# Last causal attention: one bias product for both heads, values in two 64-wide tiles, denominators summed on GpSimd

## The chip, the cores and the metric

The kernel runs on the 8 cores of one Trainium2 chip. Each core computes the whole network up to the last attention for one batch element (four cores share an element and repeat each other's work), and from there on only its own quarter of the queries. The time is that of the slowest core, in microseconds (us), from a median of runs.

## The reference, cut to what matters

Eight layers follow each other: a Mamba-like block, a two-layer transformer with local attention, a causal attention of one head, the transformer again, a rotary attention, a linear layer with sign weights, a causal attention of 16 heads with a relative bias, and the linear layer again. The change is in the attention of 16 heads (and in the semaphores of the linear layer):

```python
bias = rel_table[clip(pos_k - pos_q + 16, 0, 32)]        # one value per head and distance
q = einsum('btc,hcd->bhtd', x, Wq)                       # H = 16 heads, D = 64, C = 128
...
scores = einsum('bhtd,bhsd->bhts', q, k) / 8 + bias
scores = where(causal, scores, -inf)
w = softmax(scores)
out = einsum('bhts,bhsd->bhtd', w, v)
return out.reshape(...) @ Wp + bp
```

T is 1024, and a core has 256 of the queries (every fourth).

## The kernel before, in words

The program has five instruction queues, one for each engine and SyncE, written out by hand. A gate between two stages lets nobody go on until the four computing engines have drained. The stages are `mamba, tf, single, tf, rope, linear, multi, linear_own`. `multi` and `single` are of one class, `Causal`; `single` has one head and all queries, `multi` has `own` true, eight pairs of heads (`np` = 8, `nh` = 2) and 256 queries (`qw` = 256).

Within `multi` a pair n of heads has eight steps s. Step s takes one block of 128 keys, from the last block to the first, so that 32, 64, ... up to 256 of the queries see it. In a step:

- TensorE (`scores`) multiplies keys by queries, for each head (L1429, float32). Of the queries nearest to the block (36, or 32 in step 0) it adds, for each head, two bfloat16 products with the bias and the mask, high and low part (L1437). Both heads' scores stand in one bank of PSUM, 256 columns each.
- ScalarE (`exps`, L1542) takes the exponential of both heads into `pt`, one of three buffers.
- TensorE (`attend`, L1453), one step later, multiplies the values `vc` by `pt`. The tile `vc` has 128 columns a head: 64 of values and 64 of ones, so that the product gives the weighted values on 64 partitions and the sum of the weights, 64 times, on the others. Head 0 and head 1 use different column halves of the bank.
- Between these, TensorE prepares the next pair: queries (L1383, step 0), keys (L1388, steps 0 and 1), values (L1394, steps 1 and 2), rows of scores for the row maxima in steps 3 to 5 (L1406 and L1409, bfloat16), and the turn of the maxima in step 6 (L1416).
- VectorE casts queries and keys to bfloat16 (L1622, L1623), takes the maximum of each row piece (L1630, six a pair, then L1633 and L1635). ScalarE copies the turned maxima (L1532) and SyncE sends them by two DMAs (L1339) into a row of `qm`; the scores of the next pair wait for these (`mneg_loaded`).
- In step 2 ScalarE inverts the previous pair's denominators with two logarithms on 64 partitions (L1552) and an exponential (L1556), and VectorE multiplies (L1642, twice). After the last pair, L1494 projects.

GpSimd has no part in the pairs. Its presets are split: `prepare_pool` (L1345 to L1354) runs during the `linear` stage, the rest (L1359, L1362) at the start of `multi`. In the `linear` stage VectorE first makes signs of the weights (L1709, L1711), then the layernorm's product (L203), for which ScalarE computes the inverse deviation (L198), and then it scales and clips TensorE's product (L1715, L1718, L1721). `Transformer` has an attention whose values are products of 128 rows by 64 columns (L928), and `Rope` one of 128 by 32 (L1928).

Of the kernel before, what the change touches and what calls it, by code (L numbers as in the profile page):

```python
# [21 lines left out]
P = 128  # L22
B, S = 1, 1024
GW = 512
# [61 lines left out]
def build(nc, ins, out):  # L86
    ctx = ExitStack()
    with ctx:
# [1161 lines left out]
        class Causal:  # L1250
# [7 lines left out]
            def __init__(self, name, npairs, nh, nqueries, scale):  # L1258
# [8 lines left out]
                rw = self.reach  # L1267
                nr = nh * self.qt
                (self.kk, self.qm, self.kb, self.qb, self.vc, self.oT, self.w, self.wp, self.pt,
# [3 lines left out]
                     ("qb", [P, 2, nh, nqueries], BF16), ("vc", [P, 2, NT, 2, P]), ("oT", [P, npairs, nqueries]),  # L1273
                     ("w", [P, 3, npairs * P]), ("wp", [P, npairs, P]), ("pt", [P, 3, GW]),
# [6 lines left out]
                self.call = LN_CALLS[name]  # L1281
                self.npreset = 6 + nh + (nh == 1)
# [6 lines left out]
                if self.own:  # L1289
                    (self.tab_loaded, self.vrow_set, self.wrow_set, self.vrow_stored, self.bmf_loaded, self.own_done,  # L1290
                     self.bm_ready) = [sem(name + "_" + k) for k in (
                         "tab_loaded vrow_set wrow_set vrow_stored bmf_loaded own_done bm_ready").split()]
                self.x, self.normed = (xq[:, :], nq[:, :]) if self.own else (xT[:, 0, :], nT[:, 0, :])
# [48 lines left out]
            def prepare_pool(self, p):  # L1342
# [11 lines left out]
                p.memset(self.vc[:, :, :, :, :], 1.0).then_inc(self.preset, 1)  # L1354

            def pool(self, p):
# [9 lines left out]
                p.wait_ge(self.preset, 1 + self.npreset)  # L1366

            def pe(self, pe):
# [50 lines left out]
                def scores(n, s):  # L1419
# [7 lines left out]
                    for h in range(nh):  # L1427
# [4 lines left out]
                        if lo < hi:  # L1432
                            near = bank[e % 2][:, c0 + lo - q0:c0 + hi - q0]
                            d = lo - j * self.first
                            if self.own:
                                for part in range(2):
                                    mm = pe.matmul(near, self.cmask[:, 2, :], self.bm[:, part, nh * n + h, d:d + hi - lo],  # L1437
                                                   start=False, stop=part == 1, skip_group_check=True)
                            else:
                                mm = pe.matmul(near, identb[:, :], self.cmask[:, 1, d:d + hi - lo],  # L1440
                                               start=False, stop=True, skip_group_check=True)
                    mm.then_inc(self.score_ready, 1)

                def attend(n, s):
# [4 lines left out]
                    if first and u >= 2:  # L1449
                        pe.wait_ge(self.o_done, 1 + nh * (u - 1))  # L1450
                    base = unit * GW
                    for h in range(nh):
                        mm = pe.matmul(bank[4 + u % 2][:, self.head_cols(h, q0 - base, q1 - base)],  # L1453
                                       self.vc[:, n % 2, j, h, :], self.pt[:, e % 3, h * self.qw:h * self.qw + q1 - q0],
                                       start=first and h == 0, stop=s == self.last_step[unit] and h == nh - 1,
                                       skip_group_check=True)
                    mm.then_inc(self.pv_ready, 1)

# [32 lines left out]
                pe.wait_ge(self.o_done, 1 + nh * self.units * self.np)  # L1491
# [6 lines left out]
            def act(self, a):  # L1498
# [22 lines left out]
                def values(n, g):  # L1521
                    a.wait_ge(self.preset, 1 + 6)
                    bk = piece(n, self.gq + NG + g)
                    v4 = self.vc[:, n % 2, 4 * g:4 * g + 4, :, :].rearrange("p t h (x d) -> p t (h x) d", d=DH)
# [10 lines left out]
                def exps(n, s):  # L1535
# [6 lines left out]
                    a.activation(heads(self.pt[:, e % 3, :]), heads(bank[e % 2]), ACT.Exp, scale=self.scale)\  # L1542
                        .then_inc(self.exp_done, 1)

                def inverse(u):
                    n, unit = u // self.units, u % self.units
                    a.wait_ge(self.pv_ready, 1 + ns * n + self.last_step[unit] + 1)
                    if u >= 2:
                        a.wait_ge(self.o_done, 1 + nh * (u - 1))
# [51 lines left out]
            def dve(self, v):  # L1601
# [35 lines left out]
                def output(u):  # L1637
                    n, unit = u // self.units, u % self.units
# [677 lines left out]
```

## Time and profile before

| what | value |
|---|---|
| median of 3 runs | 1134.17 us (1133.15 to 1135.43) |
| the profiled execution, time | 1132.36 us |
| the profiled execution, span of its slowest core (5) | 1130.6 us |
| spans of the other cores | 1119.5 to 1130.4 us |
| TensorE busy | 942.5 us (83%) |
| VectorE, ScalarE, GpSimd busy | 609.8, 569.7, 124.6 us |
| mean granted TensorE clock of core 5 | 0.937 |

The span is measured from the first to the last instruction of a core; the time has 1.8 us around it. Busy times are of all stages together and say nothing on one stage. The stage `multi` runs from 948.35 us to some 1121 us of the span. TensorE's printed durations overlap, since its products are pipelined: what a product costs is read from the start of one to the start of the next.

### The profile page before, as it was taken

The numbers are of one execution on the slowest core, as the hardware profiler recorded it, in microseconds if no ns is written. First come the engines' busy times: TensorE is split into PE (matmuls) and PEld (weight loads), VectorE is DVE, ScalarE is ACT, GpSimd is POOL, SyncE is SP. The second block draws the span as 40 slices with busy tenths as digits, with TensorE's granted clock in tenths as the row PEclk, the third lists the DMA queues.
The fourth block names the chain that finished last, engine by engine and source line by source line (L and its number), as shares of the span: only waits on it lengthen the run. The fifth ranks groups of instructions, "written<-read, shape, count | busy, mean of one in ns | idle before, by whom it ended". The sixth has DMA issues, their size and how long they took to land. (4 is left out here: it accounts for less than half of the span.)

```text
span 1130.6 us, 14990 instructions; the slowest of 8 cores (1119.5 to 1130.6 us)
## 1 busy us (share of the span) xinstructions
PE 942.5 (83%) x5785; PEld 476.0 (42%) x5785; DVE 609.8 (54%) x901; ACT 569.7 (50%) x809; POOL 124.6 (11%) x101
## 2 busy tenths in 40 slices
PE   5569777698998677789889677999999985799996
PEld 2336443344444233344444333622222222588885
DVE  1668555566655232556656343888888605434341
ACT  2433116677775324666777321076766762345442
POOL 1136844000000400000000030000000005000000
PEclk9889878999999878899999988999999998799999
DMA  6200014232140001331332027400000002200000
GB/s 220 73 1 1 0 36 119 64 88 72 38 95 20 14 1 35 83 82 33 90 83 50 1 82 128 78 1 1 1 1 1 1 1 85 44 1 1 1 1 8
DMA packets 20889, 48.98 MB, mean 43 GB/s; under 512 B 5465, under 2 KB 12049, under 8 KB 19473
## 3 DMA queue, kind: packets, MB, share of 16 engines
q1 hardware_dynamic: 20818, 48.01, 17.5%
q8 instruction: 47, 0.77, 0.3%
q14 instruction: 24, 0.20, 0.1%
HBM read 21.46 MB, written 1.72 MB: 21 GB/s over the span
## 5 line engine op out<-in xcount | busy, mean ns | idle before, releaser
L2055 DVE TENSOR_REDUCE ra_mx<-ps 128x1 f32<-128x512 f32 x256 | 162.1, 685 | 47.7 <-PE ps L1898 47.7
L2000 ACT ACTIVATE ra_pt<-ps 128x1024 f32<-128x1024 f32 x128 | 123.7, 1022 | 42.9 <-PE ps L1915 42.8
L1898 PE MATMUL ps<-ra_ks,ra_qs 72*128 72x512 bf16 x256 | 90.6, 385 | 9.3 <-DMA ra_ks<-parts 8.4
L1143 DVE TENSOR_TENSOR ab<-ps,rot 128x1024 f32<-128x1024 f32 x32 | 39.2, 1225 | 79.3 <-ACT sq L1051 55.4
L1915 PE MATMUL ps<-ra_qs,ra_ks 73*128 73x512 bf16 x256 | 75.6, 380 | 4.7 <-ACT ra_pt L2000 4.5
L882 PE MATMUL ps<-hA,wl 128*128 128x512 f32 x128 | 64.4, 626 | 7.2 <-DVE nT L203 6.5
L1928 PE MATMUL ps<-ra_pt,ra_vc 128*32 128x512 f32 x512 | 68.2, 605 | 0.6 <-ACT ra_pt L2000 0.6
L1065 ACT ACTIVATE pt<-ps 128x1024 f32<-128x1024 f32 x32 | 32.8, 1024 | 52.1 <-PE ps L905 51.7
L1429 PE MATMUL ps<-cm_qm,cm_kk 128*128 128x32 f32 (+7 forms) x256 | 55.5, 327 | 4.0 <-DVE cm_bm L1658 4.0
L1542 ACT ACTIVATE cm_pt<-ps 128x64 f32<-128x64 f32 (+3 forms) x64 | 26.2, 409 | 62.7 <-PE ps L1437 62.6
L968 PE MATMUL ps<-xcf,wl 128*128 128x512 f32 x96 | 47.7, 639 | 7.0 <-DVE xcf L1190 5.7
L1898 PEld LDWEIGHTS ps<-ra_ks,ra_qs 72*128 72x128 bf16 x256 | 21.0, 97 | 72.3 <-DVE ra_mx L2055 36.0
L1453 PE MATMUL ps<-cm_pt,cm_vc 128*128 128x32 f32 (+7 forms) x256 | 50.5, 325 | 0.0
L892 PE MATMUL ps<-sq,headw 64*64 64x512 f32 x256 | 36.6, 643 | 16.4 <-ACT pt L1065 16.4
L1161 DVE SCALAR_TENSOR_TENSOR qk<-ps,ab 128x1024 f32<-128x1024 f32 x32 | 39.2, 1225 | 20.4 <-ACT ps L1060 17.8
L1151 DVE TENSOR_TENSOR ab<-xw,rot 128x1024 f32<-128x1024 f32 x32 | 39.1, 1223 | 19.3 <-DMA xw<-xs 19.2
L1046 ACT ACTIVATE xs<-ps 128x1024 f32<-128x1024 f32 x32 | 32.8, 1024 | 32.1 <-PE ps L882 32.1
L514 ACT ACTIVATE m_ev<-ps 128x512 f32<-128x512 f32 x32 | 19.1, 597 | 56.2 <-PE ps L400 56.2
L1429 PEld LDWEIGHTS ps<-cm_qm,cm_kk 128*128 128x128 f32 x256 | 42.3, 195 | 11.9 <-issue 8.0
L1870 PE MATMUL ps<-ra_wo,ident 128*128 128x256 f32 (+1 forms) x132 | 46.6, 461 | 0.0
L928 PEld LDWEIGHTS ps<-vs,pt 128*64 128x64 f32 x512 | 34.1, 144 | 27.0 <-issue 27.0
L192 ACT ACTIVATE lns<-ps 128x512 f32<-128x512 f32 (+1 forms) x15 | 8.7, 583 | 72.5 <-PE ps L184 72.5
(267 smaller groups left out, 1842.0 us busy)
## 6 DMA issues: line engine op xcount, KB each, us to landing
xw<-xs SPq DMA_DIRECT2D x128, 128.0 KB, 2.3
vs<-va SPq DMA_DIRECT2D x24, 260.0 KB, 3.2
rot<-in_rot SPq DMA_DIRECT2D x2, 2048.0 KB, 15.8
wl<-in_wl SPq DMA_DIRECT2D x2, 1606.5 KB, 15.7
ra_qs<-parts SPq DMA_DIRECT2D x12, 192.0 KB
vs<-va SPq DMA_DIRECT2D x12, 130.0 KB, 3.5
parts<-ra_pc SPq DMA_DIRECT2D x6, 256.0 KB, 2.3
cm_w<-in_cm_w SPq DMA_DIRECT2D x1, 1536.0 KB, 7.6
```

The lines of the kernel that those rows point to most:

```text
L882: mm = pe.matmul(bank[self.PROJ + j], wl[:, self.layer(u), w:w + P], hA[:, self.layer(u), u % NG * GW:(u % NG + 1) * GW], start=True, stop ...
L968: mm = pe.matmul(bank[b + x], wl[:, self.layer(u), w:w + P], xcf[:, :], start=True, stop=True)
L1143: v.tensor_tensor(ab[:, 0, :, :], ps[:, self.PROJ:self.PROJ + 2, :], rotl[l][:, 0, :, g * GW:(g + 1) * GW], ALU.mult).then_inc(self.rot_do ...
L1161: v.scalar_tensor_tensor(qk[:, q:kept + 1:kept - q, :], ps[:, self.NORM:self.NORM + 2, :], 1e12, ab[:, 0, :, :], ALU.min, ALU.mult).then_i ...
L1429: mm = pe.matmul(bank[e % 2][:, c0:c0 + q1 - q0], self.kk[:, n % 2, h, j * P:(j + 1) * P], self.qm[:, n % 2, h, q0:q1], start=h == 0, stop ...
L1453: mm = pe.matmul(bank[4 + u % 2][:, self.head_cols(h, q0 - base, q1 - base)], self.vc[:, n % 2, j, h, :], self.pt[:, e % 3, h * self.qw:h ...
L1870: pe.matmul(bank[6][:, 0:width], ident[:, :], self.wo[:, :, :].rearrange("p u f -> p (u f)")[:, 0:width], start=True, stop=True)
L1898: pe.matmul(bank[b], self.qs[0:self.TERMS, u, h, q0:q0 + P], self.ks[0:self.TERMS, u, h, a * GW:(a + 1) * GW], start=True, stop=True)\
L1915: mm = pe.matmul(bank[h], self.ks[0:self.TERMS + 1, u, h, j * P:(j + 1) * P], self.qs[0:self.TERMS + 1, u, h, half * GW:(half + 1) * GW], ...
L1928: mm = pe.matmul(bank[6][32 * h:32 * h + 32, :], self.vc[:, u, j, h, :], self.pt[:, e % 4, h % 2, :], start=j == 0, stop=j == TB - 1, skip ...
L2000: a.activation(self.pt[:, e % 4, :, :], ps[:, 2 * pair:2 * pair + 2, :], ACT.Exp, scale=float(RD) ** -0.5)\
L2055: v.tensor_reduce(self.mx2[:, z % 2, k:k + 1], bank[self.at("row", r)], AX_X, ALU.max).then_inc(self.max_done, 1)
```

## The change

Three things change in `multi`. The bias products leave the loop over the heads: one product writes the near queries of both heads, through an access pattern of two stretches, so that there are two of these products a step and not four. The values' tile has 64 columns a head and no ones; head 0 writes output partitions 0 to 63 and head 1 partitions 64 to 127, on the same columns of the bank, as two side-by-side tiles of the array. The denominators are summed by GpSimd, which adds each step's `pt` to a tile `acc`; TensorE then multiplies `acc` by a block of ones (`headw`), in step 1 of the next pair, or at the end for the last. `pt` has four buffers, and ScalarE waits also for GpSimd before it overwrites one. The inversion is one logarithm and one exponential on 128 partitions, the output one multiplication. The preset of `vc` to ones falls away for `multi`, and `acc` is cleared instead. So that there are semaphores enough, the two linear stages share theirs.

```diff
-                     ("qb", [P, 2, nh, nqueries], BF16), ("vc", [P, 2, NT, 2, P]), ("oT", [P, npairs, nqueries]),
-                     ("w", [P, 3, npairs * P]), ("wp", [P, npairs, P]), ("pt", [P, 3, GW]),
+                     ("qb", [P, 2, nh, nqueries], BF16), ("vc", [P, 2, NT, 2, DH if self.own else P]), ("oT", [P, npairs, nqueries]),
+                     ("w", [P, 3, npairs * P]), ("wp", [P, npairs, P]), ("pt", [P, self.PT, GW]), ("acc", [P, 2, nh, self.qw] if self.own else [P, 1]),
...
-                p.memset(self.vc[:, :, :, :, :], 1.0).then_inc(self.preset, 1)
+                if self.own:
+                    p.memset(self.acc[:, :, :, :], 0.0).then_inc(self.preset, 1)
+                else:
+                    p.memset(self.vc[:, :, :, :, :], 1.0).then_inc(self.preset, 1)
...
+            def denominators(self, p):
+
+                ns = len(self.steps)
+                for n in range(self.np):
+                    acc = self.acc[:, n % 2, :, :]
+                    if n >= 2:
+                        p.wait_ge(self.den_ready, n - 1)
+                        p.wait_ge(self.acc_done, (ns + 1) * (n - 1) + ns)
+                        p.memset(acc, 0.0).then_inc(self.acc_done, 1)
+                        p.wait_ge(self.acc_done, (ns + 1) * n)
+                    else:
+                        p.drain().then_inc(self.acc_done, 1)
+                    for s, (_, _, q0, q1) in enumerate(self.steps):
+                        e = ns * n + s
+                        p.wait_ge(self.exp_done, 1 + e + 1)
+                        p.wait_ge(self.acc_done, (ns + 1) * n + 1 + s)
+                        pt = self.pt[:, e % self.PT, :].rearrange("p (h q) -> p h q", h=self.nh)[:, :, 0:q1 - q0]
+                        p.tensor_tensor(acc[:, :, q0:q1], acc[:, :, q0:q1], pt, ALU.add).then_inc(self.acc_done, 1)
...
-                        if lo < hi:
-                            near = bank[e % 2][:, c0 + lo - q0:c0 + hi - q0]
-                            d = lo - j * self.first
-                            if self.own:
-                                for part in range(2):
-                                    mm = pe.matmul(near, self.cmask[:, 2, :], self.bm[:, part, nh * n + h, d:d + hi - lo],
-                                                   start=False, stop=part == 1, skip_group_check=True)
+                    if lo < hi:
+                        near = bank[e % 2][:, 0:nh * self.qw].rearrange("p (h q) -> p h q", h=nh)[:, :, lo - q0:hi - q0]
+                        d = lo - j * self.first
+                        if self.own:
+                            for part in range(2):
+                                mm = pe.matmul(near, self.cmask[:, 2, :], self.bm[:, part, nh * n:nh * (n + 1), d:d + hi - lo],
+                                               start=False, stop=part == 1, skip_group_check=True)
...
+                    if self.own:
+                        for h in range(nh):
+                            mm = pe.matmul(bank[4 + u % 2][self.rows[h], q0:q1], self.vc[:, n % 2, j, h, :],
+                                           self.pt[:, e % self.PT, h * self.qw:h * self.qw + q1 - q0],
+                                           start=first, stop=s == ns - 1, skip_group_check=True)
+                        mm.then_inc(self.pv_ready, 1)
+                        return
...
+                def denominator(n):
+                    pe.wait_ge(self.acc_done, (ns + 1) * (n + 1))
+                    for h in range(nh):
+                        mm = pe.matmul(bank[4 + n % 2][self.rows[h], self.qw:2 * self.qw], headw[:, :],
+                                       self.acc[:, n % 2, h, :], start=False, stop=True, skip_group_check=True)
+                    mm.then_inc(self.den_ready, 1)
...
                         if s >= 1:
                             attend(n, s - 1)
+                        if self.own and n >= 1 and s == 1:
+                            denominator(n - 1)
...
                     attend(n, ns - 1)
+                if self.own:
+                    denominator(self.np - 1)
...
-                    if e >= 3:
-                        a.wait_ge(self.pv_ready, 1 + e - 2)
+                    if e >= self.PT:
+                        a.wait_ge(self.pv_ready, 1 + e - self.PT + 1)
+                        if self.own:
+                            a.wait_ge(self.acc_done, (ns + 1) * ((e - self.PT) // ns) + 1 + (e - self.PT) % ns + 1)
...
+                    if self.own:
+                        a.wait_ge(self.den_ready, n + 1)
+                        a.activation(self.rd[:, u % 2, 0:self.qw], bank[4 + u % 2][:, self.qw:2 * self.qw], ACT.Ln)\
+                            .then_inc(self.rd_done, 1)
...
+                    if self.own:
+                        v.wait_ge(self.rd_done, 1 + 2 * (u + 1))
+                        v.tensor_tensor(self.oT[:, n, :], bank[4 + u % 2][:, 0:self.qw], self.rd[:, u % 2, 0:self.qw], ALU.mult)\
+                            .then_inc(self.o_done, 1)
+                        return
...
-                self.loaded, self.signed = sem(name + "_loaded"), sem(name + "_signed")
+                self.sems = earlier.sems if earlier else [plain_sem(name + "_" + k) for k in
+                                                          "loaded signed ready scaled clipped".split()]
```

## Rows read from the trace of the kernel before

**Rows 1.** Window: busy us (count) of PE, PEld, DVE, ACT, POOL; clock, DMA, GB/s

```profile
1048.30:1065.80 17.50, 17.50 (x131) 14.26 (x130) 6.82 (x14) 8.67 (x20) 0.00 (x0) 1.00 0.01 1
```

**Rows 2.** TensorE's timeline of one pair: start us, us, line, shapes, count

```profile
1050.88 0.30 PE L1429 MATMUL ps<-cm_qm,cm_kk 128*128 128x32 f32 x2
1051.02 0.20 PE L1437 MATMUL ps<-cm_bm,cm_cmask 128*128 128x32 bf16 x2
1051.08 0.39 PE L1429 MATMUL ps<-cm_qm,cm_kk 128*128 128x32 f32 x2
...
1051.87 1.02 PE L1388 MATMUL ps<-nT,cm_w 128*128 128x512 f32 x2
1052.73 0.33 PE L1429 MATMUL ps<-cm_qm,cm_kk 128*128 128x64 f32 x2
...
1053.25 0.61 PE L1453 MATMUL ps<-cm_pt,cm_vc 128*128 128x32 f32 x4
1053.70 1.10 PE L1388 MATMUL ps<-nT,cm_w 128*128 128x512 f32 x2
...
1058.67 0.38 PE L1406 MATMUL ps<-cm_kb,cm_qb 128*128 128x512 bf16 x1
...
1065.33 0.22 PE L1416 MATMUL ps<-identb,cm_negm 128*4 128x128 bf16 x1
...
1066.07 0.68 PE L1429 MATMUL ps<-cm_qm,cm_kk 128*128 128x256 f32 x2
1066.58 0.20 PE L1437 MATMUL ps<-cm_bm,cm_cmask 128*128 128x36 bf16 x2
1066.63 1.97 PE L1453 MATMUL ps<-cm_pt,cm_vc 128*128 128x224 f32 x8
1068.44 0.30 PE L1429 MATMUL ps<-cm_qm,cm_kk 128*128 128x32 f32 x2
```

**Rows 3.** TensorE's timeline, 64-wide tiles in the Transformer stage

```profile
303.80 0.27 PE L928 MATMUL ps<-vs,pt 128*64 128x65 f32 x1
303.81 0.27 PE L928 MATMUL ps<-va,pt 128*64 128x65 f32 x1
303.91 0.22 PE L928 MATMUL ps<-vs,pt 128*64 128x65 f32 x1
...
304.73 0.22 PE L928 MATMUL ps<-vs,pt 128*64 128x65 f32 x1
...
304.89 1.12 PE L975 MATMUL ps<-uh,wl 128*128 128x512 f32 x2
```

**Rows 4.** TensorE's timeline, 32-wide tiles in the Rope stage

```profile
741.49 0.38 PE L1898 MATMUL ps<-ra_ks,ra_qs 72*128 72x512 bf16 x1
741.80 1.06 PE L1928 MATMUL ps<-ra_pt,ra_vc 128*32 128x512 f32 x8
```

**Rows 5.** Groups by line, GpSimd's additions and products: count, busy us, mean ns

```profile
L536 POOL TENSOR_TENSOR m_zs<-m_zs,m_ee 128x256 f32<-128x256 f32 x8 | 5.6, 725 | 7.1 <-DVE m_ee L666 7.1
L526 POOL TENSOR_TENSOR m_xe<-m_ea,m_dtx 128x512 f32<-128x512 f32 x4 | 5.1, 1270 | 52.9 <-ACT m_ea L471 37.9 <-PE ps L356 8.6 <-DVE m_dtx L603 6.4
```

**Rows 6.** Timeline of the other engines, linear stage and one pair

```profile
938.62 3.51 POOL L1354 MEMSET cm_vc<- 128x4096 f32 x1
938.73 3.49 DVE L1709 TENSOR_SCALAR sl_w<-sl_w 128x128 f32<-128x128 f32 x1 [4.42 <-DMA sl_vec<-in_sl_v]
...
939.68 0.63 ACT L198 ACTIVATE lns<-lns 128x512 f32<-128x512 f32 x1
...
942.39 1.28 DVE L203 TENSOR_TENSOR nT<-ps,lns 128x512 f32<-128x512 f32 x2
...
1057.25 0.69 DVE L1623 CAST cm_kb<-cm_kk 64x1024 bf16<-64x1024 f32 x1
...
1065.87 1.16 SPq L1339 DMA_DIRECT2D cm_qm<-cm_mt  x2
```

**Rows 7.** DMA issues of the last stages: KB each, median us to landing

```profile
sq_vec<-in_sl_v SPq DMA_DIRECT2D x1, 1.0 KB, 1.8
```

More of the change, by code:

```diff
@@ L1267, in __init__ @@
                 rw = self.reach
+                self.PT = 4 if self.own else 3
                 nr = nh * self.qt
-                (self.kk, self.qm, self.kb, self.qb, self.vc, self.oT, self.w, self.wp, self.pt,
+                (self.kk, self.qm, self.kb, self.qb, self.vc, self.oT, self.w, self.wp, self.pt, self.acc,
                  self.rd, self.mx2, self.mx, self.negm, self.mt, self.cmask, self.rmask, self.bm,
@@ L1431, in scores @@
                                        skip_group_check=True)
[L1432 to L1441 removed]
+                    if lo < hi:
[5 more added lines that the diff above has]
+                                               start=False, stop=part == 1, skip_group_check=True)
+                        else:
+                            mm = pe.matmul(bank[e % 2][:, lo - q0:hi - q0], identb[:, :], self.cmask[:, 1, d:d + hi - lo],
+                                           start=False, stop=True, skip_group_check=True)
                     mm.then_inc(self.score_ready, 1)
@@ L1548, in inverse @@
                     if u >= 2:
-                        a.wait_ge(self.o_done, 1 + nh * (u - 1))
+                        a.wait_ge(self.o_done, 1 + self.outs * (u - 1))
+                    if self.own:
+                        a.wait_ge(self.den_ready, n + 1)
+                        a.activation(self.rd[:, u % 2, 0:self.qw], bank[4 + u % 2][:, self.qw:2 * self.qw], ACT.Ln)\
+                            .then_inc(self.rd_done, 1)
+                        a.wait_ge(self.rd_done, 1 + 2 * u + 1)
+                        a.activation(self.rd[:, u % 2, 0:self.qw], self.rd[:, u % 2, 0:self.qw], ACT.Exp, scale=-1.0)\
+                            .then_inc(self.rd_done, 1)
+                        return
                     for h in range(nh):
@@ L1638, in output @@
                     n, unit = u // self.units, u % self.units
+                    if self.own:
+                        v.wait_ge(self.rd_done, 1 + 2 * (u + 1))
+                        v.tensor_tensor(self.oT[:, n, :], bank[4 + u % 2][:, 0:self.qw], self.rd[:, u % 2, 0:self.qw], ALU.mult)\
+                            .then_inc(self.o_done, 1)
+                        return
                     v.wait_ge(self.rd_done, 1 + (nh + 1) * (u + 1))
@@ L1673, in build, with __init__ @@
         class SignLinear:
-            def __init__(self, name, ln, x, normed, after=None):
+            def __init__(self, name, ln, x, normed, after=None, earlier=None):
                 self.ln, self.ng, self.after = ln, ln.ng, after
@@ L1680, in __init__ @@
                                                  (name + "_t", [P, self.ng, width]))
-                self.loaded, self.signed = sem(name + "_loaded"), sem(name + "_signed")
-                self.ready, self.scaled = sem(name + "_ready"), sem(name + "_scaled")
-                self.clipped = sem(name + "_clipped")
+                self.sems = earlier.sems if earlier else [plain_sem(name + "_" + k) for k in
+                                                          "loaded signed ready scaled clipped".split()]
+                self.loaded, self.signed, self.ready, self.scaled, self.clipped = self.sems
+                self.base, self.loads = (earlier.ng, 32) if earlier else (0, 0)
+                self.signs = 2 if earlier else 0
                 self.call = LN_CALLS["s1"] if ln is ln_x else 0
@@ L1725, in build @@
         linear = SignLinear("sl", ln_x, xT, nT, multi)
-        linear_own = SignLinear("sq", ln_own, xq, nq)
+        linear_own = SignLinear("sq", ln_own, xq, nq, earlier=linear)
         class Rope:
```

25 lines of the change are left out of this document (15 added, 10 removed).

## Prediction

> **What bounds the kernel now.** I looked first at the stages by window. From the first pair of heads to the last, the causal attention "cm" keeps TensorE busy in every microsecond, at a granted clock of 1.00, the upper level of 2.4 GHz, while VectorE and ScalarE are busy well under half of it and GpSimd does nothing [rows 1]. So TensorE's order sets the time there, unless a chain through other engines comes to stand beside it. Next I read TensorE's timeline of one pair, from start to start, because the printed durations overlap: the pair at 1050.88 is followed by the next at 1068.44, so a pair takes 17.56 us [rows 2], eight pairs in all.
>
> Three prices come from those starts. A float32 product is two passes, and two passes of 512 columns take 0.86 us, so a pass costs 0.84 ns a column (0.216 us for 256). A pass has a floor: four passes of 32 columns take 0.45, 0.112 each [rows 2]; the weight load of 128 columns then sets the pace. And two bias products take 0.05 (1051.02 to 1051.08), but the float32 pass behind them must wait for its load: the two passes at 1066.07 last to 1066.58, 0.51 where 0.43 is due. A bias pair thus costs 0.05 in narrow steps and 0.13 to 0.14 from 128 columns up.
>
> Two other chains stand close. The row maxima: rows, VectorE, then the turn of the maxima at 1065.33, where TensorE has already waited some 0.09. From there ScalarE copies and SyncE issues two DMAs from 1065.87 [rows 6], which must have landed before the scores of 1068.44 [rows 2], 3.11 after the turn.
>
> **The bias, both heads in one.** Each step loses one of its two bias pairs; the other has 72 columns for 36, still under 0.04 each. Saved: 0.05, 0.08, 0.11, 0.13 and four times 0.14, so 0.93 us a pair.
>
> **The values.** Before, a step has four passes: 4 x (4 x 0.112 + 0.136 + 0.163 + 0.190 + 0.216) = 4.6 us, and 0.5 more for the first load behind the bias, 5.1 together. After, head 0 writes the upper and head 1 the lower 64 output partitions. The Transformer's products of this very shape (128x64) start two by two, a few ns apart: from 303.91 to 304.73 lie fourteen such rounds of 65 columns, 0.059 each [rows 3]. Rope's four 32-wide tiles likewise get eight passes of 512 columns done in 1.06 [rows 4], where one after the other they would take 3.4. So two heads take two rounds, of 0.058, 0.058, 0.083, 0.107, 0.133, 0.160, 0.190, 0.216: twice 1.0 is 2.0 us.
>
> But the array's shape changes twice in each step. Going in costs 0.09 (a product of 0.216 is followed after 0.31, 741.49 to 741.80 [rows 4]); the second round waits 0.05 for its load (303.80 to 303.91 against 0.059); coming out costs 0.10 (304.73 to 304.89) [rows 3]; and a float32 product behind it pays its own load, about 0.1, three times a pair. Steps 6 and 7 share one visit, so 7 x 0.24 + 0.3 = 2.0. The ones-product adds two rounds of 256 columns in the same shape, 0.43. Sum 4.45 for 5.1: the values save only 0.65. The Trainium skill ("TensorEngine Tiling (Array Packing)", Key Properties) has the rule that speaks against this edit: tiles work in parallel, but changing the tiling mode drains TensorE. By the first half alone the values would save 2.7 a pair; with the second, this case's rows agree, and leave 0.65.
>
> **What of the 1.6 us survives.** Two pieces don't. The last step's exponential (512 columns) is needed by the last values, and already now they start when it ends: the saving in step 6, 0.38, becomes waiting. And the last two row pieces go through VectorE (two reductions, then two small operations) in a time that no edit shortens: what step 6 saves behind them, 0.3, is waited for at the turn. TensorE reaches the turn 0.5 earlier than before and would need 2.6 from there to the next scores. The DMAs now decide: 0.54 from turn to issue, 0.60 to the second issue, and 1.8 to land, if they are like the 1 KB transfer from memory [rows 7], make 2.95. Then a pair gains 0.5 + 0.16 = 0.7; if they land earlier, up to 1.05. I take **0.8**, near the lower end, because the nearest row says 1.8.
>
> **GpSimd.** An addition of 512 columns takes 1.27 (L526), one of 256 takes 0.725 [rows 5]: 0.18 + 2.1 ns a column. A pair's 2304 columns in eight additions need 6.4 us of 16.8, plus a clear of 512 columns of 0.5: no bound. ScalarE now waits for the addition four steps back, some 8 us old. The last addition of a pair ends about 1.4 after its exponential; TensorE's ones-product comes over 2 us behind that, in step 1 of the next pair. Behind the waiting product stand the keys and values of the next pair, so were that cover gone each us would count fully. ScalarE's logarithm becomes one of 128 partitions for two, VectorE's output one for two; neither bounds.
>
> GpSimd and VectorE do meet. The casts end at 1057.94 and TensorE takes up the first row at 1058.67, 0.7 later [rows 2, 6]. In the new order that cover is about 0.3, and the addition of step 2 falls on the casts. If it holds them up by its 0.55, a pair loses 0.27. I keep this for the range.
>
> **A gain outside the loop.** Ahead of the stage, in the linear stage, GpSimd's preset of the values' tile (4096 columns, 3.51 us) runs from 938.62, and VectorE's tiny L1709, started at 938.73, takes 3.49 and ends with it [rows 6]; VectorE's chain to the end of that stage hangs on it. After, this preset has 1024 columns, about 0.9. VectorE's nT at 942.39 then waits only for ScalarE's L198, begun at 939.68 and 0.63 long, and can start at 940.35: **2.0** less. The Trainium skill gives the reason ("SBUF — State Buffer", Who interferes with whom): the two engines share a port pair, and who issues first keeps it for the whole instruction; the trace agrees with its 3.49.
>
> **The ends.** Pair 0 has no ones-product in it: 0.8 + 0.5 = 1.3. Pair 7 prepares nothing, so each visit's cost is paid in full: the bias saves 0.9, the ones-product of pair 6 takes 0.43 back, 0.5 remains. Behind the last exponential now come an addition (1.3) and the ones-product (0.7), for which the second logarithm (0.4), the second output (0.4) and half of the last values (0.4) fall away, and some of the addition lies beside these: 0.5 lost to 0.5 won, I take 0. The other Causal stage has one head and keeps its work. The linear stage's shared semaphores issue nothing.
>
> **Sum.** 6 x 0.8 + 1.3 + 0.5 + 2.0 = 8.6 us. Against the profiled execution's own 1132.36 that is 1123.8. That execution lay 1.8 below the median of the runs, 1134.17; from the median the forecast is **1125.6 us**.
>
> **Rivals.** *As forecast*, 0.7 to 1.05 a pair: 0.58. *The side chain eats most of it*: casts held up by the additions and a landing of 1.8, 0.35 a pair; 6 x 0.35 + 0.8 + 0.4 + 2.0 = 5.3, so 1128.9. For it speaks the 3.49 of L1709; against, that the casts would have to meet the addition every time: 0.20. *Cheaper changes of shape*: if the load is fetched ahead beside the wait, 1.3 a pair and 1.8 in pair 0 give 12, 1122. Against it, the maxima's chain: 0.10. *The linear stage gives nothing*, since something else was late there, and the loop little: 3, 1131 to 1133, no change: 0.07. *Slower*: leaving a narrow step's visit costs not 0.10 but the whole product, whose records last 0.22 for 65 columns, and going in waits for the bias's 0.2. Each visit then costs 0.2 to 0.25 more, seven a pair: 1.6. It decides from 0.15 a visit (8 x 7 x 0.15 = 8.4). Then 1134.17 - 8.6 + 12.8 = 1138.4. Against it: the rows of both other attentions. 0.05.
>
> The range takes the first two, and the near side of the third: 1120.5 to 1130.5. A difference under 0.2% (2.3 us) can't be told from none here. Faster 0.88, same 0.07, slower 0.05.
>
> **What the new profile would show.** Pairs some 16.8 us apart; the products of the two heads starting within 10 ns; L1709 well under 1 us; a gap of 0.3 to 0.4 ahead of the turn; GpSimd busy about 7 us a pair and nobody waiting for it but the last ones-product. I am wrong if the two heads' values don't overlap, if TensorE waits for GpSimd in step 1, or if the scores of a new pair wait for the maxima's DMA by more than 0.3.

## The result, and the profile after

The changed kernel takes 1123.44 us (median, 1121.88 to 1123.98), the kernel before beside it 1133.66 (1131.57 to 1135.43): a ratio of 0.9895, 95% interval 0.9853 to 0.9938. So it is 10.2 us faster; forecast were 8.6, and a median of 1125.6. Of the 2.2 us by which the median lies below that, 0.5 come from the kernel before, whose median was 1134.17 when the forecast was made. Executions in which half of the cores ran at a lower clock are left out of all ratios; where they were many, the median of the undisturbed ones is given and said to be that.

The profiled execution took 1123.98 us, with a span of 1122.2 on core 5. The first view is the window of one pair, from turn to turn; it answers to [rows 1].

```profile
1006.19:1022.91 16.72, 16.31 (x118) 11.37 (x118) 6.82 (x13) 8.31 (x19) 6.80 (x9) 1.00 0.00 1
```

A pair takes 16.72 us where it took 17.56, on every core. GpSimd (the fifth busy time) now works 6.80 us of them; VectorE and ScalarE are as idle as before. TensorE's sum of busy times has fallen below the window: it waits 0.4 us. Its timeline over the same pair shows where (start, duration, line, shapes, count), and answers to [rows 2]:

```profile
1005.72 0.33 PE L1482 MATMUL ps<-cm_pt,cm_vc 128*64 128x192 f32 x2
1006.19 0.22 PE L1444 MATMUL ps<-identb,cm_negm 128*4 128x128 bf16 x1
...
1007.46 0.60 PE L1482 MATMUL ps<-cm_pt,cm_vc 128*64 128x224 f32 x4
1008.22 0.65 PE L1482 MATMUL ps<-cm_pt,cm_vc 128*64 128x256 f32 x4 [0.16 <-ACT cm_pt L1594]
1008.92 0.63 PE L1457 MATMUL ps<-cm_qm,cm_kk 128*128 128x32 f32 x4
...
1011.21 0.23 PE L1465 MATMUL ps<-cm_bm,cm_cmask 128*128 128x72 bf16 x2
1011.37 0.31 PE L1482 MATMUL ps<-cm_pt,cm_vc 128*64 128x32 f32 x4
1011.51 0.63 PE L1497 MATMUL ps<-cm_acc,headw 128*64 128x256 f32 x4
1012.07 1.12 PE L1416 MATMUL ps<-nT,cm_w 128*128 128x512 f32 x2
```

From the turn (L1444) to the next pair's scores (L1457) it is 2.73 us, where it was 3.11 [rows 2]; from there to the next turn 13.99, where it was 14.45. Four values products of 224 columns last 0.60 together, for two heads and two passes each: the heads overlap. The bias products start at 1011.21 and the narrow values 0.16 later, where two wide tiles were 0.06 apart: the entry into the 64-wide form. The values of the last step wait for the exponential. What TensorE's weight loads wait for, over five pairs (sum us, times, longest):

```profile
PEld ps L1482 <- ACT cm_pt L1594: 2.8, 5, 0.6
PEld ps L1457 <- DMA cm_qm<-cm_mt: 2.5, 5, 0.5
...
PEld ps L1444 <- issue: 2.3, 5, 0.5
...
PEld ps L1434 <- DVE cm_kb L1683: 1.2, 5, 0.2
```

Three waits a pair: the last values for ScalarE, the new scores for the maxima's DMA, and the first row product for VectorE's casts. Neither of the last two stood there before. These are waits of the weight loads, which run ahead of the products; the products themselves lose less (0.16, and some 0.12 each by runs 6 and 8). The line L1444 is the gap ahead of the turn, 0.46 a pair. VectorE's timeline has the casts; the second cast of queries takes 0.71 where the first, of the same size, takes 0.28, while GpSimd's addition of step 2 runs (1015.40, 0.59 long):

```profile
1014.52 0.28 DVE L1682 CAST cm_qb<-cm_qm 64x256 bf16<-64x256 f32 x1 [8.47 <-ACT cm_kk L1564]
1014.73 0.68 DVE L1683 CAST cm_kb<-cm_kk 64x1024 bf16<-64x1024 f32 x1
1015.43 0.71 DVE L1682 CAST cm_qb<-cm_qm 64x256 bf16<-64x256 f32 x1
```

The linear stage, GpSimd and VectorE, answers to [rows 6]: the preset is 0.95 long, L1777 (L1709 before) ends with it after 0.90 instead of 3.49, and the layernorm's product starts 1.5 behind it instead of 3.7.

```profile
938.80 0.95 POOL L1359 MEMSET cm_acc<- 128x1024 f32 x1
```

```profile
938.93 0.90 DVE L1777 TENSOR_SCALAR sl_w<-sl_w 128x128 f32<-128x128 f32 x1 [4.45 <-DMA sl_vec<-in_sl_v]
939.86 0.23 DVE L1779 TENSOR_SCALAR sl_w<-sl_w 128x128 f32<-128x128 f32 x1
940.42 0.69 DVE L203 TENSOR_TENSOR nT<-ps,lns 128x512 f32<-128x512 f32 x1 [0.33 <-ACT lns L198]
```

The stretch from the first turn to the second, before and then after (window and its length, busy times of the engines shown, TensorE's alone in the first; the granted clock is the third number from the end):

```profile
971.66:995.10 23.44, 19.47 (x114) 0.71 0.01 3
```

```profile
969.32:989.47 20.15, 15.98 (x99) 11.69 (x100) 10.34 (x18) 7.06 (x16) 3.94 (x6) 0.83 0.01 2
```

It lost 3.3 us, not because of its work alone: the granted clock was 0.71 and is 0.83. Before, it stood at its lower level (1.2 GHz) for 13.7 us there on four cores of eight, 10.2 on one and 6.8 on three; after, for 6.8 on six cores and 10.2 on two. Cores 0 and 4, with 6.8 in both, went from 20.5 to 19.6 and 19.5 us.

Last, the end of the last pair on core 5:

```profile
1101.58 0.60 ACT L1594 ACTIVATE cm_pt<-ps 128x512 f32<-128x512 f32 x1 [1.06 <-PE ps L1465]
...
1102.25 1.26 POOL L1394 TENSOR_TENSOR cm_acc<-cm_acc,cm_pt 128x512 f32<-128x512 f32 x1 [0.53 <-ACT cm_pt L1594]
...
1103.57 0.65 PE L1497 MATMUL ps<-cm_acc,headw 128*64 128x256 f32 x4 [0.69 <-POOL cm_acc L1394]
1104.35 0.38 ACT L1604 ACTIVATE cm_rd<-ps 128x256 f32<-128x256 f32 x1 [2.18 <-PE ps L1497]
1104.77 0.42 ACT L1607 ACTIVATE cm_rd<-cm_rd 128x256 f32<-128x256 f32 x1
1105.21 0.43 DVE L1701 TENSOR_TENSOR cm_oT<-ps,cm_rd 128x256 f32<-128x256 f32 x1 [8.55 <-ACT cm_rd L1607]
...
1105.70 6.77 PE L1540 MATMUL ps<-cm_oT,cm_wp 128*128 128x256 f32 x16 [1.47 <-DVE cm_oT L1701]
```

Exponential, addition, ones-product, logarithm, exponential, product: each waits for the one before. Then sixteen products take 6.77 us, since the clock fell to the lower level at 1105.1, while TensorE was idle; in the kernel before they took 3.72 on this core:

```profile
1117.10 3.72 PE L1494 MATMUL ps<-cm_oT,cm_wp 128*128 128x256 f32 x16 [2.23 <-DVE cm_oT L1642]
```

Three of the eight cores have the lower clock in these products after, two had before. The waits do not differ in sum: before, TensorE was idle for 2.23 us in one piece ahead of them, and now for 0.69 and 1.47. On the two cores of before the clock fell 1.2 to 1.4 us behind the first of the products, and the end took 15.1 us; after, it fell 0.1 to 0.6 ahead of it, and the end took 15.0 to 16.5.

Summed by stretch:

| stretch, us | forecast | core 5 | mean of the 8 cores |
|---|---|---|---|
| linear stage | -2.0 | -2.1 | -1.7 |
| from there to the first turn | 0 | -0.4 | 0.0 |
| first turn to second | -1.3 | -3.3 | -2.4 |
| six pairs | -4.8 | -5.0 | -5.0 |
| last turn to final projection | -0.5 | -0.7 | -0.8 |
| final projection to the end | 0 | +3.1 | +0.4 |
| earlier stages | 0 | +0.2 | +0.2 |
| sum | -8.6 | -8.4 (by the spans) | -9.4 (mean span 1126.1 to 1116.7) |

### The profile page after: what moved, and what is told of

It is laid out like the page before. It is cut to its first block and busy times, and to the rows that moved or that the text cites. A ratio compares the mean times of both kernels' runs of the same rounds, so it can differ in the third digit from the quotient of the medians.

```text
span 1122.2 us, 14915 instructions; the slowest of 8 cores (1111.5 to 1122.2 us)
## 1 busy us (share of the span) xinstructions
PE 930.9 (83%) x5689; PEld 452.7 (40%) x5689; DVE 608.3 (54%) x893; ACT 566.2 (50%) x801; POOL 175.6 (16%) x171
## 5 line engine op out<-in xcount | busy, mean ns | idle before, releaser
L1394 POOL TENSOR_TENSOR cm_acc<-cm_acc,cm_pt 128x64 f32<-128x64 f32 (+3 forms) x64 | 50.7, 792 | 96.4 <-ACT cm_pt L1594 95.2
L1457 PE MATMUL ps<-cm_qm,cm_kk 128*128 128x32 f32 (+7 forms) x256 | 48.9, 315 | 4.3 <-DVE cm_bm L1723 4.0
L1457 PEld LDWEIGHTS ps<-cm_qm,cm_kk 128*128 128x128 f32 x256 | 40.3, 195 | 16.9 <-issue 8.7
```

What stands on the lines that cost most here:

```text
L1394: p.tensor_tensor(acc[:, :, q0:q1], acc[:, :, q0:q1], pt, ALU.add).then_inc(self.acc_done, 1)
L1457: mm = pe.matmul(bank[e % 2][:, c0:c0 + q1 - q0], self.kk[:, n % 2, h, j * P:(j + 1) * P], self.qm[:, n % 2, h, q0:q1], start=h == 0, stop ...
```

## The experiments

The questions were which of the edits pays for what, and what the waits in the pair cost. Ratios are to the kernel before. "Pitch" is from turn to turn, the same on all cores within 0.02. Runs 1 to 8 were on one chip, runs 9 to 12 on another. Stretches and waits are those of each run's one traced execution, medians those of all its executions.

**1. The preset moved.** The kernel before, with the preset of `vc` behind the gate instead of in the linear stage:

```diff
 def prepare_pool(self, p):
...
-    p.memset(self.vc[:, :, :, :, :], 1.0).then_inc(self.preset, 1)
+    if not self.own:
+        p.memset(self.vc[:, :, :, :, :], 1.0).then_inc(self.preset, 1)
...
 def pool(self, p):
...
+    if self.own:
+        p.memset(self.vc[:, :, :, :, :], 1.0).then_inc(self.preset, 1)
```

> The kernel before, with one line moved: in the last attention the preset of the values' tile (4096 columns on GpSimd) comes behind the gate, at the start of the attention stage, and not in the linear stage. My theory: this preset holds up VectorE in the linear stage, so L1709 (or what stands behind it) no longer takes 3.5 us, the linear stage of a core that was held up falls from 14.0 to about 11.9 us, pairs stay 17.56 us apart, and the time falls by 1 to 2 us. Rival (the linear stage gives nothing, something else is late there): the stage keeps its 14 us on the slowest core and the time moves by less than 0.5 us.

Measured: 1132.97 us, ratio 1.0007 (0.9982 to 1.0032). The linear stage did become shorter, 10.4 to 11.9 us on all cores where it was 10.9 to 14.1, and this is VectorE's timeline of it:

```profile
937.38 0.23 DVE L1712 TENSOR_SCALAR sl_w<-sl_w 128x128 f32<-128x128 f32 x1 [4.35 <-DMA sl_vec<-in_sl_v]
```

0.23 instead of 3.49 us with no preset beside it. That confirms the mechanism. But the time didn't move. Two losses stand against the gain. The moved preset pushes GpSimd's other presets back, and VectorE's first operation on the queries now meets them; this is core 5, GpSimd and then VectorE:

```profile
952.05 3.65 POOL L1365 MEMSET cm_kk<- 1x2048 f32 x2
```

```profile
953.90 1.95 DVE L1611 TENSOR_SCALAR nq<-nT,own 128x256 f32<-128x256 f32 x1
```

1.95 us where it took 0.45 before; on four other cores it took 1.05 to 1.20, for 0.44 to 0.71 before. So the edit did not take the meeting of the two engines away, it moved a part of it. And the first turn to the second took 23.4 to 23.8 us on seven of eight cores, with 13.7 us at the lower clock, where before it was four cores. Whether the clock answers to the shift or to the preset that now runs elsewhere is open.

**2. The bias edit alone**, in the kernel before:

```diff
-                                    mm = pe.matmul(near, self.cmask[:, 2, :], self.bm[:, part, nh * n + h, d:d + hi - lo],
+                                mm = pe.matmul(near, self.cmask[:, 2, :], self.bm[:, part, nh * n:nh * (n + 1), d:d + hi - lo],
```

> The kernel before with the bias edit alone: one product for both heads, values and denominators as before. My theory: TensorE's order sets the pair up to the turn of the maxima, and there the bias saves 0.65 us; behind the turn it saves 0.14 more, so pairs are 16.75 to 16.8 us apart and the time falls by 6 to 7 us, although the array's shape never changes. Rival (the two side-by-side tiles are what makes the change pay): the bias products themselves last 0.05 us each pair of them, 0.4 us a pair of heads, and pairs are 17.2 or more apart, the time falls by 3 us or less.

Measured: 1128.49 us, ratio 0.9954 (0.9937 to 0.9970). The pitch is 16.71: all that the whole change brings in the loop. TensorE around the turn and in step 0:

```profile
1026.84 0.22 PE L1416 MATMUL ps<-identb,cm_negm 128*4 128x128 bf16 x1
1026.99 1.13 PE L1429 MATMUL ps<-cm_qm,cm_kk 128*128 128x256 f32 x4
1027.96 0.23 PE L1437 MATMUL ps<-cm_bm,cm_cmask 128*128 128x72 bf16 x2
1028.02 1.98 PE L1453 MATMUL ps<-cm_pt,cm_vc 128*128 128x224 f32 x8
1029.84 0.53 PE L1429 MATMUL ps<-cm_qm,cm_kk 128*128 128x32 f32 x4
```

3.00 us from turn to scores, without a wait for the DMA, and 13.71 to the next turn. The linear stage is as long as before. The time fell by 4.6 us by the medians and 5.2 by the ratio, where I had expected 6 to 7: 1 to 2 us too good.

**3. The values and denominators alone**: the changed kernel with the bias as before.

```diff
-                                mm = pe.matmul(near, self.cmask[:, 2, :], self.bm[:, part, nh * n:nh * (n + 1), d:d + hi - lo],
+                                    mm = pe.matmul(near, self.cmask[:, 2, :], self.bm[:, part, nh * n + h, d:d + hi - lo],
```

> The changed kernel with the bias edit undone: two bias products for each head again, values in two 64-wide tiles, denominators on GpSimd, smaller preset. My theory: each visit to the 64-wide shape costs what the overlap saves, the ones-product comes on top; up to the turn TensorE is 0.2 us later, behind it 0.25 us sooner, so pairs are 17.45 to 17.65 us apart, no gain in the loop, and the time falls by 1.5 to 3 us, through the linear stage and the end. Rival (the tiles make the change pay): pairs 17.0 us apart or less, the time falls by 6 us or more.

Measured: 1127.77 us, ratio 0.9960 (0.9938 to 0.9982); pitch 17.13, so 0.43 less than before, 0.38 of it between turn and scores (2.73). Neither my interval for the pitch nor the rival's held it, and the time fell by 5.3, more than I had expected.

**4. The whole change**, for the same chip:

> The whole change once more, beside its parts on the same chip. My theory: pairs 16.72 us apart, the time 8 to 10 us below the kernel before, the sum of the parts to within 1.5 us. Rival (the parts stand in each other's way, or help each other): the whole differs from the sum of its parts by over 2 us.

Measured: 1123.79 us, ratio 0.9910 (0.9897 to 0.9924), pitch 16.72. In time the parts add (4.6 + 5.3 against 9.3, from a kernel before of 1133.1); in the pitch they do not (0.85 + 0.43 against 0.84). The 0.43 of run 3 shows that the values edit is worth something in the loop by itself; with the bias edit there it wins 0.27 behind the turn and loses 0.28 ahead of it. What the values edit adds to the bias edit lies outside the loop.

**5. Visits in twos.** The changed kernel, with the values of two steps issued together: four visits to the 64-wide form in a pair, not seven.

```diff
-                        if s >= 1:
-                            attend(n, s - 1)
-                        if self.own and n >= 1 and s == 1:
+                        if self.own:
+                            if s in (2, 4, 6):
+                                attend(n, s - 2)
+                                attend(n, s - 1)
+                        elif s >= 1:
+                            attend(n, s - 1)
+                        if self.own and n >= 1 and s == 2:
                             denominator(n - 1)
...
+                    if self.own:
+                        attend(n, ns - 2)
                     attend(n, ns - 1)
```

> The changed kernel, with the values products of two steps issued together, so that TensorE enters and leaves the 64-wide form 4 times in a pair of heads instead of 7. Theory that each visit costs about 0.24 us on the path from the scores to the turn: three visits less give 0.6 to 0.8 us, the pair's pitch goes from 16.72 to 15.9 to 16.2 us, and the time 4 to 6 us below the changed kernel. Rival, that the visits lie beside other work and the chain of casts, rows, maxima and turn sets the pitch: the pitch stays at 16.6 us or above and the time moves by less than 1 us, and the turn is then reached no earlier.

Measured: 1119.22 us, ratio 0.9872 (0.9859 to 0.9885), pitch 16.09; 4.6 us below run 4, as expected. TensorE up to the turn:

```profile
1011.55 0.92 PE L1457 MATMUL ps<-cm_qm,cm_kk 128*128 128x224 f32 x4
1012.31 0.23 PE L1465 MATMUL ps<-cm_bm,cm_cmask 128*128 128x72 bf16 x2
1012.47 0.82 PE L1482 MATMUL ps<-cm_pt,cm_vc 128*64 128x160 f32 x8
1013.21 0.22 PE L1444 MATMUL ps<-identb,cm_negm 128*4 128x128 bf16 x1
```

The eight products before the turn are one visit for two steps. Three visits less gave 0.63, or 0.21 each, and all of it from scores to turn (13.36); turn to scores stayed at 2.73. The 0.63 is not the visits alone: the first row product no longer waits for the late cast, which run 6 prices at 0.13. Without that it is 0.50, or 0.17 each. The price of a visit, 0.24 in the prediction, thus comes out at 0.17 to 0.21, and the rival, that visits lie in the shade, falls.

**6. Additions after the casts.**

```diff
                         p.wait_ge(self.exp_done, 1 + e + 1)
+                        if s == 2 and n + 1 < self.np:
+                            p.wait_ge(self.cast_done, 1 + 2 * self.nh * (n + 2))
```

> The changed kernel, with GpSimd's first additions of a pair held until VectorE's casts of queries and keys are done. Theory that the GpSimd addition stretches the second cast (0.71 instead of 0.29 us) and that the first row product waits for it: the cast is back at 0.29 us, the wait of the row product goes, the pitch falls by about 0.12 us to 16.60 us and the time by 0.8 us. Rival, that the cast lies beside other work: pitch 16.72 us and no change of time; if the held addition comes too late for the ones-product the pitch rises.

Measured: pitch 16.59, time 1124.05 us, ratio 0.9911 (0.9895 to 0.9928). VectorE:

```profile
1011.90 0.29 DVE L1684 CAST cm_qb<-cm_qm 64x256 bf16<-64x256 f32 x1
1012.11 0.69 DVE L1685 CAST cm_kb<-cm_kk 64x1024 bf16<-64x1024 f32 x1
```

The second cast is back at 0.29, and the pitch fell by 0.13, as expected. The time did not. The final projection stood at the lower clock on all eight cores of the profiled execution (15.2 to 16.5 us to the end), which cost at least what six pairs gave; that this holds for the other executions is not shown.

**7. Filler products at the end.** Two ahead of the last ones-product and six behind it, into a bank that nobody reads:

```diff
+                def warm(count):
+                    for _ in range(count):
+                        pe.matmul(bank[2][:, 0:GW], identb[:, :], self.kb[:, 1, 0:GW], start=True, stop=True)
+
                 if self.own:
+                    warm(2)
                     denominator(self.np - 1)
+                    warm(6)
```

> The changed kernel, with two small filler products ahead of the last ones-product and six behind it, while TensorE waits for the last reciprocals. Theory that the idle wait lets the granted clock fall and that the final projection then pays for it: the final projection takes 3.7 us on every core instead of up to 6.8 us, the stretch from its start to the end is 13.5 us on all cores, and the time 1 to 3 us below the changed kernel. Rival, that the clock falls whatever TensorE does there: the low stretch stays on some cores and the time is the changed kernel's within 0.5 us.

Measured: 1122.00 us, ratio 0.9894 (0.9881 to 0.9907). Core 5 at the end:

```profile
1101.67 0.61 PE L1537 MATMUL ps<-cm_kb,identb 128*128 128x512 bf16 x2
1102.43 0.65 PE L1497 MATMUL ps<-cm_acc,headw 128*64 128x256 f32 x4 [0.15 <-POOL cm_acc L1394]
1103.01 1.47 PE L1537 MATMUL ps<-cm_kb,identb 128*128 128x512 bf16 x6
1104.55 3.72 PE L1546 MATMUL ps<-cm_oT,cm_wp 128*128 128x256 f32 x16
```

The same sixteen products take 3.72 us, and so they do on all 16 cores of the traces of runs 7 and 9, which have the fillers. With the new ending and no fillers (the changed kernel, runs 3, 4, 5, 6 and 8) they stood in part at the lower clock on 32 of 48 cores; with the old ending (the kernel before, runs 1, 2, 10, 11 and 12), on 8 of 48. On all cores of run 7 the stretch to the end is 13.44 to 13.96, where without the fillers it reached 16.5. The start of the projection doesn't move (15.9 behind the turn). The gain in time, 1.4 to 1.8 us, is near the edge of what can be told, and its interval overlaps that of run 4.

**8. The second DMA from ScalarE.**

```diff
-                    for h in range(self.nh):
+                    for h in range(1 if self.own else self.nh):
                         sp.dma_start(self.qm[
...
+                    if self.own:
+                        a.wait_ge(self.prep_used, 1 + self.npiece * (n + 1))
+                        a.dma_start(self.qm[self.extra[1], n % 2, 1, :].rearrange("p (i t) -> p i t", t=P),
+                                    self.mt[self.qt:2 * self.qt, :]).then_inc(self.mneg_loaded, 16)
```

> The changed kernel, with the second of the two DMAs that carry the maxima of the turn issued from ScalarE's queue instead of behind the first on SyncE's. Theory that the score products wait about 0.5 us for the landing of the later of the two: turn to scores falls from 2.73 to about 2.6 us, the pitch by about 0.1 us, the time by 0.7 us. Rival, that the landing time is not set by the issue order, or that the issue costs ScalarE as much as it saves: pitch 16.7 to 16.8 us and no change.

Measured: 1123.09 us, ratio 0.9898 (0.9884 to 0.9913), pitch 16.60.

```profile
1022.20 0.22 PE L1444 MATMUL ps<-identb,cm_negm 128*4 128x128 bf16 x1
...
1024.81 0.63 PE L1457 MATMUL ps<-cm_qm,cm_kk 128*128 128x32 f32 x4
```

2.61 from turn to scores for 2.73: the DMA sets it, by 0.12. The weight load still waits 0.4 for it, but no product does. Of the time no more than 0.7 was due, and all eight cores had the lower clock in the final projection here too; its interval overlaps that of run 4.

**9. All four together.** The four edits above in one kernel.

> The changed kernel with all four edits of the runs before it: visits in twos (pitch 0.63 us less by itself), additions after the casts (0.12), second DMA from ScalarE (0.12), filler products at the end. Theory that they lie on the same chain one behind the other and add: pitch 15.8 to 15.9 us, last turn to final projection about 15.0 us, final projection to end 13.5 us on most cores, time 1115.5 to 1117.5 us. Rival, that with the visits gone one of the others lies in the shade: pitch 16.0 to 16.1 us, time 1117.5 to 1119.5 us.

Measured: 1117.07 us, ratio 0.9851 (0.9802 to 0.9900), the fastest of all; its interval is wide, and the lowest medians of runs 5 and 9 come from different chips. The pitch is 15.97, neither theory's: of 16.09 only the 0.12 of the DMA is won. Scores to turn take 13.36, as with the visits alone, although the second cast is at 0.29. In both the first row product starts 7.30 behind the pair's first scores, right behind step 3's bias products, whether the second cast is late (0.71 in run 5) or not: the rival named the mechanism, for one of the edits.

**10 and 12. Bias edit with half the preset.** The kernel of run 2, with only the 2048 columns preset that stay ones; run 12 repeats run 10.

```diff
+                if self.own:
+                    p.memset(self.vc[:, :, :, :, :].rearrange("p a t h (x d) -> p (a t) (h x) d", d=DH)[:, :, 1:3, :], 1.0)\
+                        .then_inc(self.preset, 1)
```

> The kernel before with the bias edit alone, and its preset of the values' tile cut to the 2048 columns that stay ones (the 64 values of each head are overwritten anyhow). Theory that what the values edit adds to the bias edit is mostly its smaller preset in the linear stage: VectorE's sign instruction takes 1.8 us or less where it took 3.5, the linear stage is 11.9 us or less on every core where it was up to 14, the pitch stays 16.7 us, and the time is 2 us below the bias edit alone: 1126 to 1127 us. Rival, that the gain is given back in the next two stretches as with the later preset (clock low for longer in pair 0): time 1128 to 1129 us.

> The bias edit with the half preset once more, since half of its first executions were disturbed. Theory that the smaller preset is worth about 2 us of time on top of the bias edit (1128.5): 1126 to 1127 us. Rival, that it is given back by a low clock in the first pair: 1128 to 1129 us.

Measured: ratios 0.9945 (0.9905 to 0.9984) and 0.9917 (0.9886 to 0.9949); medians of the undisturbed executions 1126.0 (six) and 1125.1 (seven), where the bias edit alone has 1127.4 (five) and the whole change 1123.8 (five). The pitch stays 16.71. On core 3 of run 12, which is held up, GpSimd and then VectorE:

```profile
954.17 1.80 POOL L1355 MEMSET cm_vc<- 128x2048 f32 x1
```

```profile
954.42 1.63 DVE L1713 TENSOR_SCALAR sl_w<-sl_w 128x128 f32<-128x128 f32 x1 [4.57 <-DMA sl_vec<-in_sl_v]
```

VectorE's 128 columns again end with the preset, whatever its length: 3.49, 1.63, 0.90. The linear stage took up to 12.7 us, 0.8 more than I expected at most. The time favours the theory, at 1.4 and 2.3 us below the bias edit; the kernel before had 1133.6 and 1132.6 beside runs 10 and 12 and 1132.9 beside run 2, so the chips hardly differ. The intervals touch that of run 2, so that is a tendency, not a proof.

**11. The same with the second DMA from ScalarE.**

```diff
-                    for h in range(self.nh):
+                    for h in range(1 if self.own else self.nh):
```

> The same as the kernel with bias edit and half preset, and the second of the maxima's DMAs issued from ScalarE's queue. Theory that the scores of the next pair wait for the landing here too: pitch from 16.71 to 16.6 us, time 0.7 us less. Rival: in this order TensorE comes to the scores later and does not wait for the DMA, pitch 16.7 us, no change.

Measured: ratio 0.9898 (0.9846 to 0.9950), pitch 16.71, turn to scores 3.00 as before. The rival held: with wide values TensorE comes later to the scores than the DMA. The same edit that is worth 0.12 in run 8 is worth nothing here.

## Why the prediction was right, and where it was not

**The loop.** Forecast were 0.8 a pair, measured 0.84, and by the forecast's two steps: TensorE's work falls by about 1.6, and half of it is waited away. That 0.84 is so near is in part luck: the forecast's own terms came to 0.7, and 0.1 was added between two bounds. Run 2 gives the first term: 0.85 of the 0.93 of the bias come through. For the values the forecast was 0.65 less work; the starts of runs 2 and 4 let it be checked. From the bias products of each step to whatever follows the values, and over the reload behind them, I get 5.65 us in run 2 and 5.64 in the changed kernel. In the latter lie the three waits (0.16 for the exponential, 0.12 for the cast, 0.12 for the DMA) and some 0.2 more idle time ahead of the turn, 0.6 together. So by this estimate the work did fall by about 0.6, and the loop got nothing for it. The prediction had said that half of the savings don't survive; what it did not say is that it is the values' half, entire, when the bias edit is there.

**The visits.** 0.24 each was read from two other stages [rows 3, 4]; taking three away gave 0.17 to 0.21 each, so the term was a little too large. The Trainium skill's rule ("TensorEngine Tiling (Array Packing)", Key Properties), that changing the tiling mode drains TensorE, agrees with these 0.17 to 0.21. That the two heads run side by side also held: four values products of 256 columns last 0.65.

**The maxima's DMA.** Here a term was mis-sized. The second DMA is issued 1.14 behind the turn, as forecast; the landing was taken as 1.8, from a load out of memory [rows 7]. Scores start 2.73 behind the turn, so at most 1.59 is landing. This gave 0.22 a pair more behind the turn than the forecast's terms (0.38 for 0.16). Ahead of the turn 0.46 came for 0.5, although this stretch holds the cast's 0.12 and a longer gap ahead of the turn (0.46 for 0.3 to 0.4); what made up for these two is not shown, so here too two errors of about 0.2 cancelled. The cast's stall was priced at up to 0.27 and left to the range; it is real, 0.13 by run 6. The prediction called itself wrong if the new scores waited for the DMA by more than 0.3: their weight load waits 0.5, but the products lose 0.12.

**GpSimd.** 6.80 us of a pair, forecast about 7. Nobody waits for it in the loop.

**The linear stage.** -2.1 on core 5, forecast -2.0; the chain L1709, L203 was read right [rows 6]. Two things were missed: cores whose vector arrives when the preset is not running had nothing to lose (10.9 us before, on cores 0 and 2), and a shorter stage alone is not a shorter time (run 1). The Trainium skill's rule ("SBUF — State Buffer", Who interferes with whom), that where VectorE works in a two-port mode, of the two engines the one that issues first keeps the shared port pair for its whole instruction, agrees with 3.49, 1.63 and 0.90 beside presets of 3.51, 1.80 and 0.95.

**The steps that failed.** First, pair 0: "0.8 + 0.5 = 1.3". By work it gained 1.0 (20.5 to 19.5 at equal clock), but core 5 gained 3.3, the mean core 2.4, because the lower clock was granted for less time. The forecast treated the clock as given; on the mean core this term is 1.1 of the 1.6 us by which the gain (10.2) exceeded the forecast (8.6). It is not the chance of one execution alone: in the traces of the kernels with 128-wide values (the kernel before, runs 1, 2, 10, 11 and 12) 20 of 48 cores had over 13 us at the lower clock there, in those with 64-wide values (all the others) 3 of 64. Second, the end: "0.5 lost to 0.5 won, I take 0". By start times that was nearly so (0.74 won up to the projection, forecast 0.5), but the clock falls while TensorE waits for the chain behind the last addition, and core 5 then pays 3.05. Run 7 shows that these waits let the clock fall, by filling them. What it does not show is why the kernel before, idle for 2.23 us at the same place, seldom paid. That it fell on core 5, the slowest, is why that execution gained only 8.4; without it core 0 would have set the time, 1.7 us sooner. On core 5 these two failed steps, 2.0 won and 3.1 lost against the forecast, nearly cancel, so the nearness of its 8.4 to 8.6 is luck.

**What stays open**: why the low stretch in pair 0 is 13.7 us on one core and 6.8 on another with the same program, and how much of run 1's gain went there and how much to VectorE's stall behind the gate; and why the clock falls sooner and more often in the new ending than in the old one, with as much idle time in both.

## What to carry to other kernels

Sum the savings by place, not by engine: with the bias edit in place, 0.6 us of removed work brought nothing, since it lay where a cast, an exponential or a DMA was due next, while three visits removed from the stretch ahead of the turn brought 0.63 at once. If an edit needs another tile shape, gather its products: beside the bias edit, the 64-wide values were worth nothing in the loop at seven visits a pair and 0.62 us a pair at four. And a chain of small operations ahead of a large product can cost more than its length: look at the granted clock of what follows, and give TensorE something to do.

## What the runs showed that I had not expected

- The final projection takes 3.72 us at the upper clock and 6.77 with the lower one, after two waits of TensorE of 0.69 and 1.47 us; eight filler products of 512 columns avoided it on all 16 cores traced. One wait of 2.23 us at the same place, in the kernel before, left the clock up until these products were done on six of eight cores.
- A cast of 256 columns on VectorE takes 0.28 us, and 0.71 when GpSimd's addition runs: 0.43 for a neighbour of 0.59.
- DMAs from tile to tile of 2 partitions by 128 land within 1.59 us of their issue, faster than the 1.8 of a load from memory.
- Of two edits that are worth 0.12 each alone, one is worth nothing once the visits are gathered (run 9), and the other nothing where the values are wide (run 11).
